# Six node-row buffers instead of four, and the node rows of a group gathered three groups ahead

**Trace summary.** How to read it: one execution, slowest core, us unless ns; L and a number is a source line. 1 busy time by engine, 2 the same in 40 slices (tenths; PEclk the granted TensorE clock), 3 DMA queues, 4 the chain that set the end, 5 groups by cost and what they waited for, 6 DMA issues and landing times.

```text
span 254.5 us, 5669 instructions; the slowest of 8 cores (248.8 to 254.5 us)
## 1 busy us (share of the span) xinstructions
PE 196.4 (77%) x2076; PEld 157.3 (62%) x2076; DVE 196.9 (77%) x521; ACT 160.7 (63%) x311; POOL 141.8 (56%) x153
## 2 busy tenths in 40 slices
PE   1974493778988777999777789779699877999830
PEld 0321272656987666788566668658478766887530
DVE  3179989797763999979985988887769897467991
ACT  2251956656932796498676689668579867887200
POOL 7000739389892195578664878777568787310100
PEclk9995577599979999999999999999799999999855
DMA  7999999968999984339999999999899996300010
GB/s 181 328 317 321 304 322 317 342 197 288 237 309 314 315 300 113 108 128 290 300 286 312 289 297 303 315 278 279 287 265 278 321 292 209 116 5 0 0 53 6
DMA packets 8769, 60.59 MB, mean 238 GB/s; under 512 B 1848, under 2 KB 2105, under 8 KB 4020
## 3 DMA queue, kind: packets, MB, share of 16 engines
q0 software_dynamic: 6256, 43.02, 54.6%
q1 hardware_dynamic: 2482, 17.18, 21.1%
HBM read 67.20 MB, written 0.33 MB: 265 GB/s over the span
## 4 chain that ended last, share of the span: by engine, by line
PE 37%; DVE 21%; POOL 17%; DMA 11%; issue 10%; ACT 1%; POOLq 0%; DVEq 0%; ACTq 0%
PE psum L453 12%; DMA x_all<-node_rows,index 11%; PE psum L363 9%; POOL raw L976 6%; PE psum L437 5%; DVE masked_own L689 5%; POOL x_all L985 5%; DVE junk L764 4%; PE psum L352 4%; PE psum L403 3%; POOL x L996 3%; PE psum L461 2%; DVE stats L666 2%; DVE row_hot L718 2%; POOL raw L914 1%
## 5 line engine op out<-in xcount | busy, mean ns | idle before, releaser
L573 ACT ACTIVATE masked<-psum,minus_one 125x448 fp8e4<-125x448 f32 x170 | 98.5, 635 | 15.3 <-PE psum L437 14.7
L453 PE MATMUL psum<-first,masked 125*128 125x257 f16 x680 | 105.2, 277 | 3.7 <-ACT masked L573 3.7
L764 DVE SCALAR_TENSOR_TENSOR junk<-raw 112x1250 fp8e4<-112x1250 f32 x68 | 102.0, 1517 | 3.5 <-ACT junk L550 3.5
L453 PEld LDWEIGHTS psum<-first,masked 125*128 125x128 fp8e4 x680 | 59.3, 99 | 9.5 <-ACT masked L573 4.1
L437 PE MATMUL psum<-moving,raw 128*128 128x112 bf16 (+1 forms) x680 | 61.8, 214 | 1.9 <-ACT ring L623 1.5
L437 PEld LDWEIGHTS psum<-moving,raw 128*128 128x128 bf16 (+1 forms) x680 | 51.7, 102 | 8.7 <-ACT ring L623 2.1
L976 POOL DMA_INDIRECT raw<-adj_rows,half_index x34 | 43.7, 1287 | 19.7 <-issue 14.9
L363 PE MATMUL psum<-first,masked_own 125*128 125x128 f16 (+1 forms) x400 | 32.7, 243 | 3.0 <-POOL first L949 3.0
L985 POOL DMA_INDIRECT x_all<-node_rows,index x17 | 26.9, 1584 | 12.2 <-PE psum L437 10.2
L363 PEld LDWEIGHTS psum<-first,masked_own 125*128 125x128 fp8e4 x400 | 28.8, 111 | 7.2 <-issue 4.9
L352 PE MATMUL psum<-raw 96*128 96x512 bf16 (+1 forms) x80 | 21.4, 360 | 13.8 <-DVE masked_own L689 13.7
(11 more groups left out here) (131 smaller groups left out, 220.1 us busy)
## 6 DMA issues: line engine op xcount, KB each, us to landing
ring<-at_own SPq DMA_DIRECT2D x5, 1562.5 KB, 24.4
raw<-at_own SPq DMA_DIRECT2D x2, 1562.5 KB, 36.8
x_all<-x_nodes SPq DMA_DIRECT2D x4, 640.0 KB, 25.5
at_keep<-at_own SPq DMA_DIRECT2D x1, 1562.5 KB, 9.5
raw<-y_t SPq DMA_DIRECT2D x1, 625.0 KB, 5.5
raw<-adj_rows,half_index POOLq DMA_INDIRECT x34, 10.7
x<-h_own SPq DMA_DIRECT2D x1, 320.0 KB, 38.8
ring<-y_nodes SPq DMA_DIRECT2D x1, 320.0 KB, 11.7
```

What stands on the lines that cost most here:

```text
L453: last = nc.tensor.matmul(sum_ps[g % 2][:, 0:SUM], masked[0:ROWS, n % MASKED, b * G:b * G + P], first[0:ROWS, j, :], start=j == 0, stop=j ...
L573: nc.scalar.activation(masked[0:ROWS, n % MASKED, 0:GROUP], bank_of("group", n)[0:ROWS, 0:GROUP], ACT.Relu, bias=minus_one[0:ROWS], satura ...
L764: nc.vector.scalar_tensor_tensor(out=junk[0:G, k % 2 * PART:(k % 2 + 1) * PART], in0=entries, scalar=1.0, in1=entries, op0=ALU.is_equal, o ...
```

**Starting point.**

- time, median of 3: 256.9 us
- the profiled execution's own time: 256.25 us
- its span, slowest core (core 1): 254.5 us
- spans of the eight cores: 248.8 to 254.5 us
- busy: PE, DVE, ACT, POOL: 196.4, 196.9, 160.7, 141.8 us
- adjacency and node gathers (q0): 43.02 MB in 6256 packets
- memory read over the span: 265 GB/s

**Task.**

```python
h = relu(layernorm(x))
a = adj * (y @ y.T)                     # 5000 x 5000
a = a / max(sum(abs(a), axis=1), 1e-12)
x = x + 0.9 * (a @ h) + 0.1 * h0        # first layer
h = relu(layernorm(x))
x = x + relu(concat([h, adj @ h], 1) @ weight + bias)   # second layer
```

**Modification.** There are six node-row buffers. Buffers 0 to 3 stay over `x_all`; buffers 4 and 5 lie in the last part of the own-column ring, which is free once the last chunk of own columns is used. Node rows of group g + 3 are gathered in iteration g, from g = 0 on and ahead of the adjacency rows of the same group; before, those of group g + 2 were gathered in iteration g, from g = 1 on. Each buffer gets its identity columns from `mark_slot` before its first use; those of buffers 4 and 5 are now written inside the loop. A node gather waits for the support of the group six before, not four before.

```diff
--- before.py
+++ after.py
@@ -68,7 +68,8 @@
     X_AFTER = 2
     AHEAD = 14
     SLOTS = 3
-    NODE_SLOTS = 4
+    NODE_SLOTS = 6
+    NODES_IN_X = 4
     EARLY_STRIPS = 7
     GROUPS = TILES // SIDE
     GROUP = SIDE * G
@@ -153,9 +154,11 @@
         raw16 = raw[:, :, :].bitcast(BF16).rearrange("p s (n two) -> p s n two", two=2)[:, :, :, 1]
         at_keep16 = at_keep[:, :, :].bitcast(BF16).rearrange("p t (n two) -> p t n two", two=2)[:, :, :, 1]
 
-        node_area = x_all[:, OWN_TILES:TILES, :].rearrange("p t f -> p (t f)")[:, 0:NODE_SLOTS * NODE]
-        node = node_area.rearrange("p (s n) -> p s n", n=NODE)
-        node16 = node_area.bitcast(BF16).rearrange("p (s n two) -> p s n two", n=NODE, two=2)[:, :, :, 1]
+        x_area = x_all[:, OWN_TILES:TILES, :].rearrange("p t f -> p (t f)")
+        ring_area = ring[:, RING - 1, :, :].rearrange("p t i -> p (t i)")
+        nodes = [x_area[:, s * NODE:(s + 1) * NODE] for s in range(NODES_IN_X)]
+        nodes += [ring_area[:, s * NODE:(s + 1) * NODE] for s in range(NODE_SLOTS - NODES_IN_X)]
+        nodes16 = [a.bitcast(BF16).rearrange("p (n two) -> p n two", two=2)[:, :, 1] for a in nodes]
 
         area = ring[:, :, :, :].rearrange("p r t i -> p (r t i)")
 
@@ -417,9 +420,9 @@
                 def turn_moving(g):
 
                     pe.wait_ge(node_in[g % NODE_SLOTS], 16 * (g // NODE_SLOTS + 1))
-                    pe.wait_ge(slots_marked, NODE_SLOTS)
+                    pe.wait_ge(slots_marked, min(g + 1, NODE_SLOTS))
                     wait_bank(pe, "moving", g)
-                    nc.tensor.transpose(bank_of("moving", g)[:, 0:G], node[0:G, g % NODE_SLOTS, 0:P],
+                    nc.tensor.transpose(bank_of("moving", g)[:, 0:G], nodes[g % NODE_SLOTS][0:G, 0:P],
                                         ident[0:G, 0:G]).then_inc(moving_turned, 1)
 
                 def turn(n):
@@ -465,7 +468,7 @@
 
                 def support_tile(g):
                     pe.wait_ge(tile_split, g + 1)
-                    support(G, step_of(g), node16[:, g % NODE_SLOTS, A_AT:NODE], False, g == LISTED - 1)
+                    support(G, step_of(g), nodes16[g % NODE_SLOTS][:, A_AT:NODE], False, g == LISTED - 1)
 
                 def turn_own(r):
 
@@ -955,7 +958,7 @@
                            wide[0:ROWS, s % 2, :].rearrange("p (a f) -> p a f", f=F)).then_inc(split, 1)
 
                 def mark_slot(s):
-                    nc.gpsimd.tensor_copy(node[0:G, s, 0:G], ident[0:G, 0:G]).then_inc(slots_marked, 1)
+                    nc.gpsimd.tensor_copy(nodes[s][0:G, 0:G], ident[0:G, 0:G]).then_inc(slots_marked, 1)
 
                 def skipping(again, last_row):
 
@@ -982,7 +985,7 @@
                     if g >= NODE_SLOTS:
 
                         pool.wait_ge(supported, OWN_TILES + g - NODE_SLOTS + 1)
-                    nc.gpsimd.indirect_dma_start(node[0:G, g % NODE_SLOTS, G:NODE], None, node_rows,
+                    nc.gpsimd.indirect_dma_start(nodes[g % NODE_SLOTS][0:G, G:NODE], None, node_rows,
                                                  bass.IndirectOffsetOnAxis(index[0:G, g:g + 1], 0),
                                                  **skipping(g >= NODE_SLOTS, N - 1)).then_inc(node_in[g % NODE_SLOTS], 16)
 
@@ -993,9 +996,9 @@
                     if g >= 2:
 
                         pool.wait_ge(tile_rectified, g - 1)
-                    link(nc.gpsimd.tensor_tensor(x1[0:G, step_of(g), :], node[0:G, s, H_AT:H_AT + F],
+                    link(nc.gpsimd.tensor_tensor(x1[0:G, step_of(g), :], nodes[s][0:G, H_AT:H_AT + F],
                                                  tenth[0:G, :].to_broadcast([G, F]), ALU.mult))
-                    nc.gpsimd.tensor_tensor(x1[0:G, step_of(g), :], x1[0:G, step_of(g), :], node[0:G, s, X_AT:X_AT + F],
+                    nc.gpsimd.tensor_tensor(x1[0:G, step_of(g), :], x1[0:G, step_of(g), :], nodes[s][0:G, X_AT:X_AT + F],
                                             ALU.add).then_inc(started, 1)
 
                 def low_tile(g):
@@ -1028,9 +1031,11 @@
                     gather_raw(SLOTS - 1, h)
                 start_tile(0)
                 for g in range(LISTED):
-                    if 0 < g < LISTED - 2:
-                        gather_node(g + 2)
                     if g + SLOTS < LISTED:
+                        if NODES_IN_X <= g + SLOTS < NODE_SLOTS:
+                            wait_chunk_used(pool, CHUNKS - 1)
+                            mark_slot(g + SLOTS)
+                        gather_node(g + SLOTS)
                         gather_raw(g + SLOTS, 0)
                     if g > 0:
                         low_tile(g - 1)
```

**Effect.** Change in run time: -2.8%.

The changed kernel took 249.87 us, the median of 4 runs (247.32 to 250.95), beside 258.13 us for the kernel before in the same job. The ratio is 0.972, 95% interval [0.966, 0.978]: faster by 2.8%, some 7 us (the ratio is taken from the fast runs alone, so it isn't the quotient of the two medians). The profiled executions' spans on the slowest core (core 1 in both) are 254.5 us before and 248.6 us after; the mean of its eight cores' spans is 251.4 us before and 243.7 us after.

A forecast was written before the change was run, and what follows sets the result against it. The prediction took late node rows, held by buffers, to bound the groups, then DMA at 8.2 us per group. A 12.5 us gain less 1.6 us for the clock, net 11 us, gave 256.9 - 11 = 246 us, range 240.5 to 252.5.

The forecast's parts named there:

- The wait goes: TensorE, before label transposes, 116 to 216 us: all 16.3 us of waiting for node rows should go.
- unchanged tail: After the groups, to the end of the kernel: the time was claimed to stay as before.
- The reason, a buffer not free: Node gather of group g + 2 waits for the support matmul of group g - 2; six buffers remove 16.3 us.
- VectorE's pace of 7.7 us: In the eleven groups: VectorE's own period without its 15.0 us of waits for TensorE, 7.7 us per group.
- The DMA term: Gathers in the groups: 2.53 MB at 308 GB/s, 8.2 us per group, half the deficit absorbed by early adjacency gathers.
- The sum: Whole kernel: gain of 12.5 us, between 10 and 15, net 11 us after a clock loss; 246 us.
- The clock term: TensorE in the groups: being busier may cost one more group at the lower clock, 1.6 us.
- The rival that the prediction named: Gathers in the groups: saturated memory keeps 296 GB/s, 8.9 us per group, near 254 us; within 2% had chance 0.13.
- The strongest rival: Gathers in the groups: eight cores already saturate memory, time near 254 us; within 2% had chance 0.13.

**Why the prediction was right in time and wrong in its reason.**

**The wait goes: right.** It was forecast that the 16.3 us of waits in front of the label transposes vanish. They did, on every core. The forecast of an unchanged tail held as well: from the last of these transposes to the end core 1 took 30.3 us before and 30.1 us after.

**The reason, a buffer not free: wrong.** The prediction put the wait down to the gather of node rows being held until the support matmul (L461, the one that adds a finished group to the second layer) had read the buffer. With six buffers alone, and the old lead, the kernel took 256.93 us against 256.85 us, ratio 0.998 [0.993, 1.004], and the waits were 16.1 us, where the kernel before had 16.3 us. In the kernel before, GpSimd had waited for TensorE in front of these gathers 7.6 us in 10 groups, 0.8 us in each. The two rows that the prediction read as cause and effect, the support matmul at 130.88 us and the transpose at 135.45 us, belong to different buffers. The transpose waited for a gather issued before that matmul:

```profile
123.49 1.03 POOL L985 DMA_INDIRECT x_all<-node_rows,index  x1 [0.36 <-issue]
...
132.49 1.81 POOL L985 DMA_INDIRECT x_all<-node_rows,index  x1 [0.92 <-PE psum L437]
```

The gather that the support matmul at 130.88 us did release is the second of these, and its rows were transposed at 144.28 us. From issue to transpose both took 12 us; over the groups it is 7 to 12 us, and 10.0 us for the gather at 151.91 us.

These 10 us were the queue. A group is 112 node rows of 897 and 112 adjacency rows of 5000 float32 numbers, 0.40 MB and 2.24 MB. The node rows were issued behind the adjacency rows of their own group, which weren't needed yet: the node gather at 151.91 us stands behind half-row gathers at 145.37 and 148.38 us, and such a gather landed 7.8 to 13.9 us after its issue. With 21% of a group's bytes left out of the kernel before, and buffers, lead and order as they were, the wait fell from 16.3 to 4.4 us. What works in the change is then the third group of lead, which puts the node rows ahead of their own group's adjacency rows in the queue. It is what is left of the change when the buffers alone gave nothing; the lead with fewer buffers wasn't tried. In the changed kernel the node rows issued at 161.46 us are transposed at 181.46 us, with no wait.

```profile
161.46 1.02 POOL L988 DMA_INDIRECT x_all<-node_rows,index  x1 [0.35 <-issue]
...
181.46 0.26 PE L425 MATMUL psum<-ident,x_all 112*128 112x112 f32 x1
```

**VectorE's pace of 7.7 us: the number right, where it applied; whose pace it is, not shown.** The first five groups took 7.7 us each. With fewer bytes twelve groups took 7.6 us each (117.18 to 208.42 us, core 7), with no wait of TensorE for a DMA. But from 118 to 202 us of that run TensorE was busy 80.81 of 84 us and VectorE 80.51, so the runs don't tell which of the two set it.

**The DMA term: mis-sized twice; this is the step that cost the accuracy.** It took 308 GB/s from a stretch of 9 us in which the engines were full, and 43.02 MB (all that these gathers moved) / 17 = 2.53 MB for a group, which gave 8.2 us per group, and it let spare lead cover half the deficit. The mean rate over 84 us was 292 GB/s before and 285 GB/s after. And a full group is 0.40 + 2.24 = 2.64 MB; 17 of them would be 44.9 MB, more than was moved, so not every group was full and the mean is too small for those that were. A full group needs 2.64 / 0.292 = 9.0 us before and 2.64 / 0.285 = 9.3 us after. Measured were 8.9 and 9.2 us for the last seven groups. Lead in time did cover everything, but only for five groups. Before, a half-row gather of adjacency rows landed 7.8 to 13.9 us after its issue:

```profile
DMA to landing us min/median/max: 7.8/10.7/13.9
```

In the changed kernel such a gather, issued at 196.33 us, is still waited for at 216.66 us, 20 us later, when the three buffers' lead is spent:

```profile
196.33 1.01 POOL L979 DMA_INDIRECT raw<-adj_rows,half_index  x1 [0.15 <-issue]
...
216.66 0.37 PE L440 MATMUL psum<-moving,raw 128*128 128x112 bf16 x4 [0.52 <-DMA raw<-adj_rows,half_index]
```

**The sum.** Forecast were 12.5 us less 1.6 us for the clock, 11 us. The lead over the kernel before rose to 9.2 us and ended at 5.7 us at the last transpose, because the last seven groups took 9.2 us each, more than the (224.21 - 161.87) / 7 = 8.9 us of the kernel before. The runs gained some 7 us (249.87 us). The clock term had the wrong sign: the forecast charged 1.6 us for a busier TensorE at a lower clock, but the granted clock from 118 to 202 us rose, from 0.98 to 1.00 on core 1 and from 0.94 to 0.98 before to 0.98 to 1.00 after over the eight cores.

That the time fell inside the range is in part luck. The change carried both the buffers and the longer lead, so the forecast didn't depend on which of the two does the work; for the buffers alone the same reason gave a forecast of 0.97 to 0.98, and 0.998 was measured. The rival that the prediction named, a rate that stays near 296 GB/s and a time near 254 us, was right in the rate and wrong in the time: the groups at the end took 9.2 us each, but the lead had been gained by then. Its sum didn't hold together either: 2.53 MB at 296 GB/s is 8.5 us, and the 8.9 us it gave fits the 2.64 MB of a full group.

**Main cause of the outcome.** The gain comes from the third group of lead, with which the node rows pass their own group's adjacency rows in the queue, and not from the buffers by themselves (ratio 0.998). What bounds it is bytes. Both kernels move the same bytes at the same rate, 283 to 297 GB/s, while the groups run. The change lets TensorE use what was already on its way, and starts the transfers earlier: the DMA share from 106 to 112 us is 0.82 on core 1, where it had been 0.42. It does not raise the rate, and at 283 to 297 GB/s a full group needs 9.3 to 8.9 us, so the gain is bounded by the lead that the adjacency rows had to spare. The bytes show it: with a fifth fewer per group, the changed kernel takes 240.62 us and the kernel before 242.51 us; the late waits go, and so does most of the difference between the two.

**Which limit the rate is.** The strongest rival was that eight cores saturate the memory. With cores 1, 3, 5 and 7 gathering nothing, in one run, the even cores' rate was 295 GB/s on average against 291 GB/s, and their mean span 242.6 us against 242.4 us. So traffic of the odd cores isn't what holds the even ones back. What is left is each core's own transfers (DMA share 0.91 to 0.95) or traffic among the even cores, and neither was tried by itself. The Trainium skill, "DMA: Bandwidth & Descriptors", section "Measured (HBM→SBUF, 128 partitions, SWDGE, issued from GpSimd)", says: "With both cores of the HBM domain streaming, each gets roughly half the domain's bandwidth (≈358 GB/s)", and has 425 GB/s for one core alone with 16 MB transfers. Here neither figure is reached: the gathers ran at 283 to 303 GB/s, and quiet odd cores gave the even ones 1.5% on average, so for these gathers the measurement decides. No trace here shows which two cores share a memory.

**The order of the gathers** was tried too: with the second half-row gather issued ahead of GpSimd's wait for ScalarE, the kernel took 250.06 us, ratio 0.970 [0.960, 0.979], the same as the change. GpSimd then waited for the three buffers themselves (7.2 and 6.0 us on the slowest core).

**What to carry to other kernels.**

When a small gather comes late, look at what stands ahead of it in the queue before you add buffers: compare the issuing engine's own wait (0.8 us here) with the time from issue to use (10 us). Moving a small, urgent transfer ahead of a large, patient one gives what the large one has to spare, and no more; then the mean rate over the whole stretch, not its best window, sets the pace. To know whether a stretch is bound by bytes, leave a fifth of them out: here that took 6% off the kernel before and 4% off the changed one (240.62 against 249.87 us). And take the bytes of a full group from its shape, not from the total divided by the number of groups.

**What the runs showed of the hardware.**

The rate of gathered rows stayed at 283 to 303 GB/s at a DMA share of 0.91 to 0.97, from 118 to 202 us, in every kernel with full rows and with the odd cores quiet as well, although the first stretch of the program shows slices of up to 342 GB/s. I had not expected that quiet odd cores would leave it nearly as it was. A core without gather traffic, but with every instruction left, spans 231.0 to 236.0 us; the odd cores of the changed kernel span 241.9 to 248.6 us.
